# Layer 2's passes over the edges: two products in place of four for the neighbours' maxima, and a ring of 64 gathered chunks in place of 40

## The chip, the cores and the metric

The program runs on one core of a Trainium2 chip, in one launch. The metric is the device time of that launch in microseconds. The kernel before has a median of 2885.03 us over 3 runs (2883.11 to 2889.9).

## The reference

Four graph layers run one after the other on 3125 nodes of 128 features and 50000 edges sorted by their target: a weighted sum over neighbours (layer 0), a mean over neighbours (layer 1), two rounds of graph attention beside two rounds of a weighted graph convolution (layer 2), and a diffusion of nine steps (layer 3). Each is added to its input after a layer norm and a relu. The change lies in layer 2, whose attention is, cut to what matters:

```python
def _seg_softmax(logits, seg, n):
    m = jax.ops.segment_max(logits, seg, num_segments=n)
    z = jnp.exp(logits - m[seg])
    s = jax.ops.segment_sum(z, seg, num_segments=n)
    return z / jnp.maximum(s[seg], 1e-16)
...
        for h in range(W.shape[0]):
            Wh = x @ W[h]
            es = Wh @ a_src[h]
            ed = Wh @ a_dst[h]
            e = jax.nn.leaky_relu(es[src] + ed[dst], LRELU_ALPHA)
            att = _seg_softmax(e, dst, n)
            out = jax.ops.segment_sum(att[:, None] * Wh[src], dst, num_segments=n)
```

There are 8 heads. The maximum over all edges of one target is what the change's first half computes in another way; the rows fetched by `src` are what its second half buffers in another depth.

## The kernel before, in words

The kernel is written engine by engine: each stage is a set of functions `sp`, `act`, `pool`, `dve`, `pe`, which each issue their engine's instructions in the order written, and the engines meet by semaphores alone. A wait that is not yet met stops everything behind it on that engine.

Layer 2 has two passes over the edges, both from `layer2_edges(i, ...)`, with i = 0 and 1; between them lies `layer2_mid`. The 50000 edges make 392 chunks of 128, and 8 chunks make a batch, so a pass has 49 batches. For each chunk POOL issues one gather (`gather`, L229, a DMA by a list of indices), which fetches 128 rows of 264 words from a table in DRAM into a slot of the ring G. The ring has RB = 5 batches, 40 slots. The first 40 gathers of a pass go out without a wait; a later one, for chunk c, waits in `pool` until the sums of chunk c - 39 are done (`e2_mm`, which TensorE raises with L1800).

What a batch b needs is spread over several rounds p of ten steps q. The loops over p and q at the end of `dve`, `pe` and `act` are the written order. In round p:

- SP loads the batch's rows of the target's scores from `ed_table` (L1563, eight small loads) and its targets from `dst_flat` (L1567).
- VectorE makes the one-hot matrix of batch p (L1586, then a cast of the targets, L1591), the flags at which the target changes (L1601 to L1605), and the logits (L1621, L1623), which read the gathered rows.
- TensorE turns the one-hot (`turn`, L1745), ScalarE copies it out (`turned`, L1841), and TensorE looks the target's score up with it (`look_up`, L1752).
- TensorE turns the logits so that a (chunk, head) pair lies on a partition and the 128 edges along it (`turn_logits`, L1758); ScalarE copies (L1847). One round later VectorE scans them forward and backward (`scans`, L1631 and L1637). Now ML holds, for each edge, the maximum over its target's edges in the same chunk.
- A target may continue in the chunk before or after. Two rounds on, `exchange` carries the last column of ML to the next chunk and the first column to the one before: four products of 64x64 shift matrices, cut out of `wide`, with single columns (L1768 and L1770 into one column of a bank, L1771 and L1773 into the other). Two act within the batch, two on the batch beside it. It waits for the second scan of batch b + 1 (`e2_bw`). VectorE's `maxima` (L1645, L1649, L1651, L1655) take the result, wait for `e2_ex`, and subtract; ScalarE does the exponential (L1851), TensorE turns it back (L1780), ScalarE copies (L1857, L1865, L1866).
- VectorE multiplies the gathered rows of each chunk by their weights (`spread`, L1667 in the first pass, L1671 in the second), and TensorE sums each chunk (`sums`, L1794, L1795 and L1800 in the first pass; L1797, L1798 and L1800 in the second). ScalarE keeps what neighbouring groups share (L1873, L1874) and stores (L1885, L1888).

In the second pass `busy` (L1736) issues products that nobody reads between the sums, and the node stages of layer 3 are woven in (L2435 to L2525). In the first pass neither is there.

The lines that say how TensorE's order runs in a round are these; `sums_at` has eight of the ten steps, each with one chunk of batch p - 3 or p - 4:

```python
if c is not None:
    sums(c)
    busy(512, *(() if i and p >= min(nodes.begins) else (256,)))
...
if q == 1 and p < NBATCH:
    turn(p)
if q == 3 and 2 <= p < NBATCH + 2:
    exchange(p - 2)
if q == 4 and p < NBATCH:
    look_up(p)
```

## Time and profile before

| | |
|---|---|
| median of 3 runs | 2885.03 us (2883.11 to 2889.9) |
| the profiled execution's own time | 2872.26 us |
| its span, first to last instruction | 2870.1 us |
| TensorE products busy | 2371.9 us, 83% of the span |
| TensorE weight loads busy | 2038.0 us, 71% |
| VectorE busy | 1460.7 us, 51% |
| ScalarE busy | 1217.0 us, 42% |
| POOL busy | 1201.9 us, 42% |
| the 392 gathers of the first pass, of the second | 397.8 us, 398.7 us |

One execution of the program is profiled; its time lies 12.8 us under the median of the runs. Busy shares are averages over stages with different limits, so the stretches of the trace say more: the first pass lies at about 762 to 1425 us of the span, `layer2_mid` from there to about 1462, and the second pass to about 2190. What a releaser's name means: "remote" and "another core or an unknown queue" stand where a wait ended and the profile knows no instruction that ended then; "issue" is where it knows no wait. Records of matmuls carry a modelled end.

### The profile page before, as it was taken

To read this page: it belongs to the slowest core of one execution; us is meant where nothing else is said; L and a number is where in the kernel's file an instruction comes from. 1 tells how busy PE (TensorE), PEld (TensorE's weight loads), DVE (VectorE), ACT (ScalarE), POOL (GpSimd) and SP (SyncE) were. 2 spreads that over 40 slices of the span, in tenths; PEclk is the share of its full clock that TensorE was granted. 3 is DMA by queue.
4 is the path that set the end of the run, shared out by engine and by line. 5 is a ranking of instruction groups with operands and counts; after the bars stand their busy time and mean duration, and the time that the engine had idled before them with its cause. 6 is when DMAs were issued, how large, how long until landed. Compare 5 with 4: busy or idle time off the path is not lost.

```text
span 2870.1 us, 51094 instructions
## 1 busy us (share of the span) xinstructions
PE 2371.9 (83%) x12213; PEld 2038.0 (71%) x12278; DVE 1460.7 (51%) x6251; ACT 1217.0 (42%) x5361; POOL 1201.9 (42%) x1243
## 2 busy tenths in 40 slices
PE   2578778777448888888948989998898999999998
PEld 1456656655348877787935778887777988888887
DVE  4566666666435455455424555556663333333333
ACT  2455555555413333333322443444455444444443
POOL 3666565560256666666144666566623000000000
PEclk9985565568655555555569777578789999999999
DMA  3122222225323333333142333333335200000001
GB/s 85 51 76 64 84 85 84 85 83 144 109 79 91 93 91 91 90 93 97 36 115 72 89 96 86 89 94 90 96 130 203 68 26 23 23 23 23 23 23 56
DMA packets 190498, 226.66 MB, mean 79 GB/s; under 512 B 67087, under 2 KB 150488, under 8 KB 190072
## 3 DMA queue, kind: packets, MB, share of 16 engines
q0 software_dynamic: 50176, 131.74, 16.6%
q1 hardware_dynamic: 133214, 88.18, 10.4%
q10 hardware_dynamic: 6810, 3.40, 0.4%
q8 instruction: 110, 1.80, 0.2%
q14 instruction: 188, 1.54, 0.2%
HBM read 183.63 MB, written 39.54 MB: 78 GB/s over the span
## 4 chain that ended last, share of the span: by engine, by line
PE 63%; issue 12%; DVE 7%; another core or an unknown queue 7%; ACT 4%; SPq 1%; ACTq 1%; DMA 0%; POOL 0%; DVEq 0%; POOLq 0%
PE banks L2831 8%; PE banks L2827 8%; PE banks L1736 5%; PE banks L1797 4%; PE banks L887 4%; PE banks L1794 4%; PE banks L860 4%; PE banks L1795 4%; PE banks L863 3%; PE banks L1800 3%; PE banks L2833 2%; PE banks L2438 2%; PE banks L877 2%; PE banks L1798 2%
## 5 line engine op out<-in xcount | busy, mean ns | idle before, releaser
L229 POOL DMA_INDIRECT arena<-gat_table,arena x392 | 398.7, 1017 | 337.8 <-PE banks L1800 163.4
L229 POOL DMA_INDIRECT arena<-value_table,arena x392 | 397.8, 1015 | 329.2 <-DMA ed_table<-arena 112.7
L2827 PE MATMUL banks<-counts,u_parts 128*128 128x448 f32 x1323 | 491.7, 372 | 2.9 <-DVE u_parts L2960 2.9
L2831 PE MATMUL banks<-counts_even,u_parts 128*128 128x448 f32 x1323 | 486.4, 368 | 0.0
L229 POOL DMA_INDIRECT arena<-h_table,arena x392 | 375.8, 959 | 235.4 <-PE banks L863 136.1
L860 PE MATMUL banks<-arena 128*128 128x425 bf16 x392 | 202.5, 516 | 154.9 <-ACT arena L917 118.3
L3011 DVE CAST counts_even<-counts 128x448 fp32r<-128x448 bf16 x450 | 162.7, 389 | 304.1 <-PE banks L2831 275.6
L1794 PE MATMUL banks<-arena 128*128 128x17 f32 x784 | 227.7, 371 | 51.0 <-issue 32.0
L2827 PEld LDWEIGHTS banks<-counts,u_parts 128*128 128x128 f32 x1323 | 249.6, 189 | 24.0 <-ACT arena L2455 3.0
L2831 PEld LDWEIGHTS banks<-counts_even,u_parts 128*128 128x128 f32 x1323 | 249.8, 189 | 21.4 <-ACT counts_even L2935 0.3
L1794 PEld LDWEIGHTS banks<-arena 128*128 128x128 f32 x784 | 201.8, 318 | 59.5 <-issue 34.0
L863 PEld LDWEIGHTS banks<-arena 128*128 128x128 f32 x784 | 226.6, 300 | 8.2 <-issue 3.9
L1795 PE MATMUL banks<-arena 128*128 128x17 f32 x784 | 230.6, 375 | 0.0
L1797 PE MATMUL banks<-arena 128*128 128x136 f32 x784 | 208.5, 356 | 18.1 <-issue 14.8
L914 ACT ACTIVATE arena<-banks 128x400 f32 x392 | 209.5, 534 | 31.9 <-issue 20.0
L1795 PEld LDWEIGHTS banks<-arena 128*128 128x128 f32 x784 | 214.2, 333 | 0.0
L1885 ACT ACTIVATE arena<-banks 128x32 f32 (+1 forms) x784 | 187.7, 239 | 60.7 <-issue 39.2
L1736 PE MATMUL banks<-arena 128*128 128x512 bf16 (+1 forms) x540 | 208.2, 444 | 5.7 <-DMA ed_table<-arena 4.3
L2935 ACT ACTIVATE counts_even<-counts 128x896 fp32r<-128x896 bf16 x123 | 117.4, 954 | 207.5 <-PE banks L2831 194.7
L860 PEld LDWEIGHTS banks<-arena 128*128 128x128 bf16 x392 | 48.0, 122 | 216.4 <-ACT arena L917 149.9
L1873 ACT ACTIVATE arena<-banks 128x2 f32<-128x2 f32 (+1 forms) x262 | 45.5, 174 | 366.2 <-PE banks L1800 239.4
L1797 PEld LDWEIGHTS banks<-arena 128*128 128x128 f32 x784 | 169.7, 242 | 36.9 <-issue 18.9
(288 smaller groups left out, 5010.7 us busy)
## 6 DMA issues: line engine op xcount, KB each, us to landing
arena<-ed_table SPq DMA_DIRECT2D x784, 0.5 KB
arena<-turned_rows SPq DMA_DIRECT2D x27, 448.0 KB, 3.3
adj_rows<-arena SPq DMA_DIRECT2D x5, 2400.0 KB
counts<-adj_rows SPq DMA_DIRECT2D x1, 7200.0 KB, 20.3
adj_rows<-arena SPq DMA_DIRECT2D x4, 1600.0 KB, 7.9
arena<-h_table,arena POOLq DMA_INDIRECT x392
arena<-value_table,arena POOLq DMA_INDIRECT x392
arena<-gat_table,arena POOLq DMA_INDIRECT x392
```

What stands on the lines that cost most here:

```text
L229: return e.indirect_dma_start(into, None, table, bass.IndirectOffsetOnAxis(ap=index.bitcast(U32), axis=0))
L860: e.matmul(banks[:, c % RBANK, W1:CS], BY_LO[:, kx, :], BY_HI_D[:, kx, 0:CC], start=True, stop=True, skip_group_check=True)
L863: e.matmul(banks[:, c % RBANK, 0:W1], G[:, k, :], S[:, c // BC % 2, c % BC, :], start=False, stop=True, skip_group_check=True).then_inc(l0 ...
L914: e.activation(first.of(C, j), windows_in(j)[:, 1:, 0:WIN], ACT.Copy, scale=SMALL).then_inc(l0_counted, 1)
L1736: e.matmul(banks[:, 7, 0:n], identb, spare[:, 0:n], start=True, stop=True, skip_group_check=True)
L1794: e.matmul(pv[:, 0, :], rows[:, 0:D], OHF[k3][:, j, :], start=begins, stop=True, skip_group_check=True)
L1795: e.matmul(pv[:, 1, :], rows[:, D + H:], OHV[k3][:, j, :], start=False, stop=True, skip_group_check=True)
L1797: e.matmul(pv[:, 0:H, :], rows[:, 0:D], S[c % RS][:, 0:H, :], start=begins, stop=True, skip_group_check=True)
L1885: e.activation(first.of(acc, c), sums_in(c)[:, :, 0:WIN], ACT.Copy).then_inc(e2_acc, 1)
L2827: e.matmul(banks[:, 2 * r, 0:HALFW], weight, C_odd[:, w0:w0 + HALFW], start=start, stop=stop)
L2831: x = e.matmul(banks[:, 2 * r + 1, 0:HALFW], weight, tile(n), start=start, stop=stop)
L3011: e.tensor_copy(into, counts).then_inc(d_even_dve, 1)
```

## The change

There are two edits, both in `layer2_edges`, beside a line in `build` and one in `layer2_mid`.

The first changes `exchange`. A small tile ENDS of 128 partitions and 8 columns, cleared once a pass by VectorE, takes the first and the last column of ML of a batch: ScalarE copies the two columns twice (`ends`), onto partitions 0 to 63 for the batch itself and onto partitions 64 to 127, two columns off, for its neighbour. Then one column of ENDS holds what the batch and the one before it hand on, and `exchange` is two products over 128 partitions in place of four over 64. It waits for the copies of batch b + 1 (`e2_ends`) where it waited for the scan. `scans` waits for the copies in place of the exchange before it reuses a buffer.

The second makes the ring of the first pass 8 batches, 64 slots, and starts it lower in the arena, at `mid_end`; `layer2_mid` is told to stay below that. The second pass keeps 5 batches and its place.

```diff
+        mid_end = 9 * NP // 2
...
-            RB = 5
+            RB = 5 if i else 8
             RING = RB * BC
-            G = at(ring_at, [RING, row])
+            G = at(ring_at if i else mid_end, [RING, row])
...
+            R5 = 4
+            ENDS = space.get([2 * R5])
...
+            rows_before = lambda k: before(8, k)
...
-            rows0 = [16 * len(range(k, NC, L0_RING)) + 16 * BC * before(RB, k) for k in range(RB)]
+            rows0 = [16 * len(range(k, NC, L0_RING)) + 16 * BC * rows_before(k) for k in range(RB)]
...
+            def ends_beside(b):
+                k = 2 * b % (2 * R5)
+                return ENDS[64:P, k:k + 2]
+            def ends_own(b):
+                k = (2 * b + 2) % (2 * R5)
+                return ENDS[0:64, k:k + 2]
+            def to_next(b):
+                k = (2 * b + 1) % (2 * R5)
+                return ENDS[:, k:k + 1]
+            def to_former(b):
+                k = (2 * b + 2) % (2 * R5)
+                return ENDS[:, k:k + 1]
+            def first_and_last(b):
+                return ML[b % R4][:, 0:P:P - 1]
...
+                e.memset(ENDS, 0.0)
...
-                    if b >= R4 - 1:
-                        e.wait_ge(e2_ex, nb0 + b - R4 + 2)
                     if b >= R4:
+                        e.wait_ge(e2_ends, nb0 + b - R4 + 1)
                         e.wait_ge(e2_m2, nb0 + b - R4 + 1)
...
-                    e.wait_ge(e2_bw, nb0 + min(b + 2, NBATCH))
+                    e.wait_ge(e2_ends, nb0 + min(b + 2, NBATCH))
                     if b:
                         e.wait_ge(e2_m2, nb0 + b)
-                    e.matmul(o[:, 0:1], wide[0:64, P - H:P - H + 64], me[:, P - 1:P], start=True, stop=pr is None)
-                    if pr is not None:
-                        e.matmul(o[:, 0:1], wide[0:64, P + 64 - H:P + 128 - H], pr[:, P - 1:P], start=False, stop=True)
-                    x = e.matmul(o[:, 1:2], wide[0:64, P + H:P + H + 64], me[:, 0:1], start=True, stop=ne is None)
-                    if ne is not None:
-                        x = e.matmul(o[:, 1:2], wide[0:64, P - 64 + H:P + H], ne[:, 0:1], start=False, stop=True)
-                    x.then_inc(e2_ex, 1)
+                    e.matmul(o[:, 0:1], wide[:, P + 64 - H:P + 128 - H], to_next(b), start=True, stop=True)
+                    e.matmul(o[:, 1:2], wide[:, P + H:P + 64 + H], to_former(b), start=True, stop=True).then_inc(e2_ex, 1)
...
+                def ends(b):
+                    e.wait_ge(e2_zero, i + 1)
+                    e.wait_ge(e2_bw, nb0 + b + 1)
+                    if b >= R5 - 1:
+                        e.wait_ge(e2_ex, nb0 + b - R5 + 2)
+                    e.activation(ends_own(b), first_and_last(b), ACT.Copy)
+                    e.activation(ends_beside(b), first_and_last(b), ACT.Copy).then_inc(e2_ends, 1)
...
                         if q == 2 and p < NBATCH:
                             turned(p)
+                        if q == 2 and 1 <= p <= NBATCH:
+                            ends(p - 1)
...
-            space = Space(at, 2 * NP, ring_at)
+            space = Space(at, 2 * NP, mid_end)
```

In the order of the instructions this moves three things. POOL, around the first pass (`value_table`) and the second (`gat_table`), before:

```order
L229 DMA arena<-h_table,arena 128x128 [waits l0_summed] x382
L229 DMA arena<-value_table,arena 128x264 [waits adj_saved,tables_stored,node_stored0]
L229 DMA arena<-value_table,arena 128x264 x39
L229 DMA arena<-value_table,arena 128x264 [waits e2_mm] x352
L229 DMA arena<-gat_table,arena 128x264 [waits adj_saved,tables_stored]
```

and now:

```order
L230 DMA arena<-h_table,arena 128x128 [waits l0_summed] x382
L230 DMA arena<-value_table,arena 128x264 [waits adj_saved,tables_stored,node_stored0]
L230 DMA arena<-value_table,arena 128x264 x63
L230 DMA arena<-value_table,arena 128x264 [waits e2_mm] x328
L230 DMA arena<-gat_table,arena 128x264 [waits adj_saved,tables_stored]
```

63 gathers follow the first without a wait where 39 did, and 328 in place of 352 wait for a chunk's sums.

TensorE, in one round of the first pass, from `turn` over one chunk's sums and `exchange` to `look_up`, before:

```order
L1745 MATMUL banks<-arena 128x128 [waits e2_sum,e2_ot,e2_windows]
L1794 MATMUL banks<-arena 128x17 [waits e2_hi,gathered1,e2_spread]
L1795 MATMUL banks<-arena 128x17
L1800 MATMUL banks<-arena 27x17 [waits e2_split]
L1768 MATMUL banks<-arena 64x1 [waits e2_m2,e2_bw]
L1770 MATMUL banks<-arena 64x1
L1771 MATMUL banks<-arena 64x1
L1773 MATMUL banks<-arena 64x1
L1794 MATMUL banks<-arena 128x17 [waits e2_hi,gathered1,e2_spread]
L1795 MATMUL banks<-arena 128x17
L1800 MATMUL banks<-arena 27x17 [waits e2_split]
L1752 MATMUL banks<-arena 128x64 [waits e2_sum,e2_bd,e2_ot]
```

and now, with `turn` at L1773, the sums at L1814 to L1820, `exchange` at L1793 and L1794 and `look_up` at L1780:

```order
L1773 MATMUL banks<-arena 128x128 [waits e2_sum,e2_ot,e2_windows]
L1814 MATMUL banks<-arena 128x17 [waits e2_hi,gathered1,e2_spread]
L1815 MATMUL banks<-arena 128x17
L1820 MATMUL banks<-arena 27x17 [waits e2_split]
L1793 MATMUL banks<-arena 64x1 [waits e2_m2,e2_ends]
L1794 MATMUL banks<-arena 64x1
L1814 MATMUL banks<-arena 128x17 [waits e2_hi,gathered1,e2_spread]
L1815 MATMUL banks<-arena 128x17
L1820 MATMUL banks<-arena 27x17 [waits e2_split]
L1780 MATMUL banks<-arena 128x64 [waits e2_sum,e2_bd,e2_ot]
```

Two products are gone, and the wait of the first one left is for ScalarE's copies, `e2_ends`, not for VectorE's scan, `e2_bw`.

ScalarE, in the same round, now (L1861 is `turned`, L1874 and L1875 are `ends`, L1913 and L1916 store sums):

```order
L1916 ACTIVATE arena<-banks 27x16
L1861 ACTIVATE arena<-banks 128x128 [waits e2_edm,e2_turned]
L1874 ACTIVATE arena<-arena 64x2 [waits e2_ex,e2_bw,e2_zero]
L1875 ACTIVATE arena<-arena 64x2
L1913 ISA [waits e2_acc,e2_shared]
L1913 ACTIVATE arena<-banks 128x2x16
```

The copies stand right behind `turned`, so TensorE's `exchange` now waits for what TensorE's own `turn` released one chunk of sums earlier. 98 batches have two such copies each; before, a store followed `turned`.

## Rows read from the trace of the kernel before

**Rows 1.** The page's chain of waits that ended last, shares by engine.
```profile
PE 63%; issue 12%; DVE 7%; another core or an unknown queue 7%; ACT 4%; SPq 1%; ACTq 1%; DMA 0%; POOL 0%; DVEq 0%; POOLq 0%
```

**Rows 2.** Busy time by stretch: first pass (three stretches), second pass (two).
```profile
core 0: us, PE busy (x) PEld busy (x) DVE busy (x) ACT busy (x) POOL busy (x), PEclk, DMA share, GB/s
763.70:814.10 50.40, 3.01 (x9) 1.58 (x9) 4.35 (x22) 3.59 (x9) 38.40 (x40) 0.50 0.41 107
...
840.00:1361.00 521.00, 445.16 (x2218) 412.80 (x2217) 266.48 (x1399) 161.46 (x1182) 340.67 (x334) 0.50 0.34 91
1372.00:1403.00 31.00, 31.00 (x157) 29.07 (x156) 17.32 (x92) 10.73 (x81) 4.79 (x5) 0.50 0.11 28
1462.00:1512.30 50.30, 15.84 (x52) 6.44 (x54) 1.37 (x7) 1.99 (x4) 37.83 (x40) 0.64 0.40 107
1573.00:2121.00 548.00, 495.87 (x2935) 427.70 (x2987) 319.88 (x1551) 238.37 (x1381) 339.27 (x332) 0.74 0.34 90
```

**Rows 3.** Timeline of one exchange and its maxima: start, length, what [idle before <-releaser].
```profile
1012.28 0.37 PE L1768 MATMUL banks<-arena 64*64 64x1 f32 x2
...
1013.23 0.61 PE L1794 MATMUL banks<-arena 128*128 128x17 f32 x2
...
1015.72 0.95 POOL L229 DMA_INDIRECT arena<-value_table,arena  x1 [0.31 <-issue]
...
1017.98 0.35 DVE L1649 SCALAR_TENSOR_TENSOR arena<-arena,banks 64x128 f32<-64x128 f32 x1 [6.29 <-remote]
...
1019.29 0.61 PE L1794 MATMUL banks<-arena 128*128 128x17 f32 x2 [2.29 <-DVE arena L1667]
```

**Rows 4.** Waits in the first pass: us in total, times, longest.
```profile
DVE arena L1649 <- remote: 187.7, 39, 7.2
...
ACT arena L1841 <- remote: 53.7, 21, 4.0
```

**Rows 5.** Timeline of the second pass's train: a look-up and its logits.
```profile
1484.91 0.69 PE L1752 MATMUL banks<-arena 128*128 128x64 f32 x2 [11.10 <-issue]
...
1514.99 0.23 DVE L1621 TENSOR_TENSOR arena<-banks,arena 128x64 f32<-128x64 f32 x1 [45.05 <-remote]
```

**Rows 6.** Timeline of SP's row loads of batches 0 and 2, first pass.
```profile
764.51 3.86 SPq L1563 DMA_DIRECT2D arena<-ed_table  x8
...
786.71 29.03 SPq L1563 DMA_DIRECT2D arena<-ed_table  x8
```

**Rows 7.** Timeline: the first pass's first sum and the 41st gather.
```profile
827.29 0.61 PE L1794 MATMUL banks<-arena 128*128 128x17 f32 x2 [5.16 <-DVE arena L1667]
...
829.38 0.94 POOL L229 DMA_INDIRECT arena<-value_table,arena  x1 [15.33 <-PE banks L1800]
```

**Rows 8.** Waits from 815 to 830, just behind the first pass's train.
```profile
PE banks L1768 <- issue: 27.9, 1, 27.9
...
DVE arena L1591 <- DMA arena<-dst_flat: 7.5, 1, 7.5
```

**Rows 9.** Busy time of L1800 alone (one a sum) in the steady stretch.
```profile
840.00:1361.00 521.00, 65.47 (x335) 33.50 (x335) 0.50 0.34 91
```

**Rows 10.** Groups of the first pass: two of ScalarE's copies; busy us, mean ns.
```profile
L1874 ACT ACTIVATE arena<-banks 27x1 f32<-27x1 f32 x131 | 19.1, 146 | 0.0
...
L1866 ACT ACTIVATE arena<-arena 128x72 bf16<-128x72 f32 x49 | 12.6, 258 | 0.0
```

**Rows 11.** Timeline of a round in which the turned one-hot is copied late.
```profile
1185.11 0.29 PE L1745 MATMUL banks<-arena 128*128 128x128 bf16 x1
...
1186.23 0.37 PE L1768 MATMUL banks<-arena 64*64 64x1 f32 x2
...
1188.42 0.28 ACT L1841 ACTIVATE arena<-banks 128x128 f32<-128x128 bf16 x1 [1.34 <-remote]
```

**Rows 12.** Waits in the second pass.
```profile
ACT arena L1841 <- remote: 58.0, 18, 5.3
```

**Rows 13.** Groups: half a product of the exchange, first pass, then second.
```profile
L1770 PE MATMUL banks<-arena 64*64 64x1 f32 x96 | 16.7, 242 | 0.0
...
L1770 PE MATMUL banks<-arena 64*64 64x1 f32 x96 | 12.8, 201 | 0.0
```

More of the change, by code:

```diff
@@ L1472, in build @@
         e2_sum, e2_z, e2_zt, e2_ztc, e2_fw, e2_bw = sem("e2_sum"), sem("e2_z"), sem("e2_zt"), sem("e2_ztc"), sem("e2_fw"), sem("e2_bw")
-        e2_ex, e2_m1, e2_m2, e2_less, e2_exp, e2_back, e2_a = (sem(f"e2_{k}") for k in ("ex", "m1", "m2", "less", "exp", "back", "a"))
+        e2_ends, e2_ex, e2_m1, e2_m2, e2_less, e2_exp, e2_back, e2_a = (sem(f"e2_{k}") for k in ("ends", "ex", "m1", "m2", "less", "exp", "back", "a"))
         e2_spread, e2_mm, e2_kept, e2_shared, e2_acc, e2_sacc = (sem(f"e2_{k}") for k in ("spread", "mm", "kept", "shared", "acc", "sacc"))
@@ L1760, in exchange @@
                 def exchange(b):
-                    me = ML[b % R4]
-                    pr = ML[(b - 1) % R4] if b else None
-                    ne = ML[(b + 1) % R4] if b < NBATCH - 1 else None
                     o = banks[0:64, 3, 0:2]
-                    e.wait_ge(e2_bw, nb0 + min(b + 2, NBATCH))
+                    e.wait_ge(e2_ends, nb0 + min(b + 2, NBATCH))
                     if b:
                         e.wait_ge(e2_m2, nb0 + b)
-                    e.matmul(o[:, 0:1], wide[0:64, P - H:P - H + 64], me[:, P - 1:P], start=True, stop=pr is None)
-                    if pr is not None:
-                        e.matmul(o[:, 0:1], wide[0:64, P + 64 - H:P + 128 - H], pr[:, P - 1:P], start=False, stop=True)
-                    x = e.matmul(o[:, 1:2], wide[0:64, P + H:P + H + 64], me[:, 0:1], start=True, stop=ne is None)
-                    if ne is not None:
-                        x = e.matmul(o[:, 1:2], wide[0:64, P - 64 + H:P + H], ne[:, 0:1], start=False, stop=True)
-                    x.then_inc(e2_ex, 1)
+                    e.matmul(o[:, 0:1], wide[:, P + 64 - H:P + 128 - H], to_next(b), start=True, stop=True)
+                    e.matmul(o[:, 1:2], wide[:, P + H:P + 64 + H], to_former(b), start=True, stop=True).then_inc(e2_ex, 1)
                 def turn_back(b):
```

## Prediction

> **What bounds the kernel now.** I read the chain of waits first. TensorE holds 63% of it, and 7% ends on "another core or an unknown queue" [rows 1]; with a single core that label asks for an explanation. Next come the busy times by stretch [rows 2]. Layer 2's first pass has three regimes there. While POOL issues its first 40 gathers in one train (763.7 to 814.1), TensorE is busy 3.0 us of 50.4. In the steady stretch (840 to 1361), with 334 gathers in it, TensorE is busy 445.16 us of 521.00, so 75.8 us are idle. From 1372 on, after nearly the last gather, TensorE is busy 31.00 us of 31.00. The granted clock is 0.50, the lower level of 1.2 GHz, in all of them, so the clock does not tell them apart; the gathers do.
>
> What a gather does to the others is seen in the timeline. The exchange of one batch begins on TensorE at 1012.28 and is over by 1013.23, when the next sum is issued; VectorE's maxima, whose other waits were long over, begin at 1017.98, released by "remote" [rows 3]. In between POOL issues three gathers, the last at 1015.72 and 0.95 long. So a finished TensorE instruction becomes visible only some 1.3 us after the gathers pause (1017.98 against 1015.72 + 0.95), and TensorE then stands 2.29 us before the next sum. In the first pass 39 of 49 maxima wait so, 187.7 us in all [rows 4]. The second pass's train shows it at its worst: a look-up issued at 1484.91 releases the logits at 1514.99, 2.7 us after the train's end, and TensorE was busy 15.8 us of 50.3, fillers among them [rows 2, 5]. SP's row loads suffer too: 8 issues take 3.86 us at first, 29.03 us deep in the train [rows 6].
>
> **The ring of 64, start.** 24 more gathers no longer wait for a sum. The train's spacing is 50.40 / 40 = 1.26 us, so it ends 24 x 1.26 = 30.2 us later, near 844 [rows 2]; the next gather waits for the first sum, as the one at 829.38 does now [rows 7]. In the second half of the old train nothing moved: TensorE stood 27.9 us before the first exchange, which came just after the train [rows 8]. After the train VectorE waited 7.5 us more for destination rows [rows 8]; the longer train has room for those loads even at 29.03 / 8 = 3.6 us an issue, so this part is not lost again: 30.2 - 7.5 = **+22.7 us**. Bounds: 0, if the pipeline's start goes on under the train as it did in the first half; +30.2, if nothing does. The Trainium skill ("DMA: Bandwidth & Descriptors", Rules for kernel authors) advises to issue a DMA early, compute, and wait late, because the fixed cost then overlaps. By that rule this term would be 0 and the sum below -2.6; the trace does not agree, with 3.0 us of products in 50.4 us of early gathers.
>
> **The ring of 64, end.** The last gather is issued 24 sums, three batches, earlier. Idle per sum in the steady stretch is 75.8 / 335 = 0.226 us [rows 2, 9], and without gathers it is none: 24 x 0.226 = **-5.4 us**. In the steady stretch itself a gather still follows each finished sum one for one; deeper buffers change no count there, so 0.
>
> **Exchange on TensorE.** Four products become two. Four take 1013.23 - 1012.28 = 0.95 us [rows 3]; a product over 128 rows instead of 64 is not in the trace, and since the loads of 64 columns stay, I take half: 0.47 us a batch (bounds 0 and 0.95). In 8 batches behind the last gather, 5 old and 3 new, TensorE is the bound and the saving counts whole: 8 x 0.47 = **-3.8 us**.
>
> **Exchange's new wait.** It waited for VectorE's second scan and the last maxima. Now two copies on ScalarE stand between, queued behind the copy of the turned one-hot (L1841), which needs a TensorE result of the same round. A copy is not shown at 64x2; the nearest are 146 ns (27x1) and 258 ns (128x72) [rows 10]; I take 0.35 us for both, overlapping (bounds 0.2 and 0.52). Behind them on ScalarE are the stores of sums, which nobody awaits at once; behind exchange on TensorE are the sums, the look-up and everything else. Where the turned copy comes promptly this costs nothing. Where it is late: turn issued 1185.11, exchange begun 1186.23, copy begun 1188.42 [rows 11]; the new exchange could begin at 1188.42 + 0.28 + 0.35 = 1189.05, 2.8 us later. By the waits on "remote" this happens in 21 batches of the first pass and 18 of the second [rows 4, 12]: 59 and 50 us. Part is idle that TensorE has anyway: the look-up waits for the same copy, and the sums behind wait for the late maxima. I set half the idle against it: 75.8 / 2 = 38 in the first pass, (548.00 - 495.87) / 2 = 26 in the second [rows 2]. The shorter exchange takes off 0.47 x 41 = 19.3, and, scaled by 201 to 242 ns a product half [rows 13], 0.39 x 49 = 19.1. First pass 59 - 38 - 19.3 = **+1.7**; second 50 - 26 - 19.1 = **+4.9**. Bounds over both: -38.4, all waits covered; +109, nothing covered and nothing saved.
>
> ScalarE's 196 copies at 0.2 to 0.52 us a pair, 20 to 51 us in all, lie beside TensorE on an engine busy 161 us of 521 [rows 2]; were that cover gone, they would cost just this. One more clear on VectorE a pass, ahead of the first batch and under the train, and the scans' freed wait for an exchange two batches back, count nothing.
>
> **Sum.** 22.7 - 5.4 - 3.8 + 1.7 + 4.9 = +20.1 us on the profiled execution's 2872.26, so 2892. That execution lies 12.8 us under the median of the runs shown, 2885.03; on the median I forecast **2905 us**, slower by 0.7%. What a measurement of this kernel can tell from no change is about 0.2%, 5.8 us.
>
> **Rivals.**
> Rival 1, faster: TensorE's instruction count decides. Place: the exchange in both passes; price: 0.47 and 0.39 us a batch, no new wait, -38.4. For it: TensorE is busy 445 of 521 and 496 of 548 us [rows 2]. Against it: the maxima wait 187.7 us for a result that is done. It decides once no more than 38.4 - 13.5 = 24.9 us of late copies stay uncovered, 9 of the 39 at 2.8 us; 13.5 is what the ring costs with the 8 batches taken off. Time, with all covered: 2885 + 22.7 - 5.4 - 3.8 - 38.4 = 2860.
>
> Rival 2, faster still: the waits named "remote" are gathered rows that land late, and fetching further ahead ends them. Then no train cost, and the 328 gathered sums run at the free rate: -328 x 0.226 = -74, less 3.8, plus the 6.6 of the new wait: 2814. Against it: maxima read no gathered row, and the look-up [rows 5] neither.
>
> Rival 3, slower: the late copy is not covered. +59 + 50 - 38.4 in place of +6.6: 2885 + 13.5 + 70.6 = 2969. For it: the wait stands ahead of all of TensorE's queue. Against it: late maxima already leave it idle afterwards.
>
> Rival 4, no change: the 24 gathers cost nothing because the start goes on beneath them, as the fronts of two batches did in the train's first 24 us (up to 27.9 us before the first exchange [rows 8]). Against it: the stand of 27.9 us in the second half. -5.4 - 3.8 + 6.6 = -2.6: 2882. The rule cited above from the Trainium skill would make it this one.
>
> **Chances.** Forecast 0.55 (2885 to 2930), rival 1 0.15, rival 2 0.05, rival 3 0.10, rival 4 0.15. Faster by over 0.2%: 0.15 + 0.05, 0.05 of rival 4 and 0.02 of the forecast's spread, 0.27. Within 0.2%: 0.10 of rival 4 and 0.04, 0.14. Slower: 0.59. The range 2850 to 2950 holds the forecast and rivals 1 and 4; rivals 2 and 3 are left out. The forecast's own range is 2885 to 2930.
>
> **What would show it.** Right: POOL's first train in the first pass is 64 long and ends near 844; the first sum (827.29 now [rows 7]) comes at about 850; the stretch after the last gather is three batches longer; the exchange takes about 0.5 us and, where the turned copy is late, begins right behind ScalarE's copies; the steady stretch keeps 1.55 us a sum within 0.05. Wrong: first sums before 835; a steady stretch under 1.45 us a sum (rival 1 or 2) or over 1.65 (rival 3); a second pass that moves by more than 20 us either way.

## The result and the profile after

The changed kernel's median is 2917.51 us over 18 runs (2905.71 to 2935.75); the kernel before has 2894.87 us over 18, the three of the first timing among them. The ratio is 1.0083 with a 95% interval of 1.006 to 1.0105: slower by 0.8%. Here and below a ratio is estimated without a kernel's slow runs, those over 1.5% above its fastest, and need not equal the quotient of two medians; where it is turned into us, it is taken of before's median. The profiled execution of the changed kernel has a span of 2915.4 us. That of before (span 2870.1 us, time 2872.26) was quicker than any of the 18 runs, so the difference of the two profiles overstates the change by some 20 us; I come back to where those lie.

The chain of waits of the changed kernel, shares by engine, beside [rows 1]:

```profile
PE 66%; issue 13%; ACT 5%; DVE 5%; another core or an unknown queue 5%; ACTq 2%; SPq 2%; DMA 1%; POOL 1%; DVEq 0%; POOLq 0%
```

"Another core or an unknown queue" lost 2 points, TensorE gained 3. The busy times by stretch answer to [rows 2]: the first pass's train, its steady stretch, the stretch behind the last gather, then the second pass's train and the second pass from its first to its last sum.

```profile
core 0: us, PE busy (x) PEld busy (x) DVE busy (x) ACT busy (x) POOL busy (x), PEclk, DMA share, GB/s
763.70:845.00 81.30, 5.22 (x18) 3.00 (x18) 7.89 (x38) 6.05 (x20) 60.86 (x64) 0.50 0.41 108
870.00:1361.00 491.00, 404.43 (x1941) 373.58 (x1941) 253.13 (x1324) 167.75 (x1201) 321.41 (x317) 0.50 0.34 92
1363.90:1441.00 77.10, 76.96 (x369) 72.02 (x369) 40.48 (x213) 30.59 (x227) 0.00 (x0) 0.50 0.09 24
1481.00:1531.00 50.00, 18.58 (x62) 7.54 (x64) 3.09 (x17) 1.99 (x4) 37.45 (x40) 0.65 0.39 106
1557.00:2201.00 644.00, 578.10 (x3250) 499.40 (x3311) 360.98 (x1748) 289.93 (x1661) 358.38 (x352) 0.73 0.33 91
```

The train has 64 gathers in place of 40, and TensorE is busy 5.2 us of 81.3 in it. The steady stretch is what it was: 491.00 us for 317 sums, 1.549 us each, against 521.00 / 335 = 1.555 before [rows 2, 9]. Behind the last gather TensorE is busy all the time, now for 64 sums.

The timeline at the end of the train, with VectorE's cast of the targets (L1620), the first sum (L1814), the exchange (L1793, L1794) and the 65th gather; it answers to [rows 3, 7]:

```profile
842.90 0.95 POOL L230 DMA_INDIRECT arena<-value_table,arena  x1 [0.30 <-issue]
853.15 0.70 SPq L1595 DMA_DIRECT2D arena<-dst_flat  x1
853.65 0.22 DVE L1620 CAST arena<-arena 64x130 f32<-64x130 int32 x1 [30.68 <-DMA arena<-dst_flat]
854.34 0.61 PE L1814 MATMUL banks<-arena 128*128 128x17 f32 x2 [30.22 <-issue]
...
856.08 0.38 PE L1793 MATMUL banks<-arena 128*64 128x1 f32 x2
856.32 0.35 PE L1794 MATMUL banks<-arena 128*64 128x1 f32 x2
856.43 0.94 POOL L230 DMA_INDIRECT arena<-value_table,arena  x1 [12.57 <-PE banks L1820]
856.60 0.61 PE L1814 MATMUL banks<-arena 128*128 128x17 f32 x2
```

The first sum comes at 854.34; before it came at 827.29 [rows 7]. That is 27.05 us. The exchange takes 856.60 - 856.08 = 0.52 us. SP's queue in the same stretch shows why the first sum was so late, row loads of batches 0, 2 and 3, to be held against [rows 6]:

```profile
764.54 3.86 SPq L1591 DMA_DIRECT2D arena<-ed_table  x8
...
790.32 27.58 SPq L1591 DMA_DIRECT2D arena<-ed_table  x8
...
827.00 26.15 SPq L1591 DMA_DIRECT2D arena<-ed_table  x8
853.15 0.70 SPq L1595 DMA_DIRECT2D arena<-dst_flat  x1
```

Before, the loads of batch 3 began at 820.70, behind the train, and took 3.79 us. Now they begin under it and take 26.15, and the targets for which VectorE waits are issued behind them; the weighting of rows that the first sum needs stands behind that wait in VectorE's order.

The waits of the first pass behind the train, beside [rows 4]: VectorE's maxima (L1677 now), TensorE's exchange (L1793) and ScalarE's copy of the turned one-hot (L1861):

```profile
DVE arena L1677 <- remote: 90.5, 21, 7.1
...
PE banks L1793 <- issue: 45.6, 21, 4.2
...
ACT arena L1861 <- remote: 41.2, 13, 4.3
...
DVE arena L1677 <- issue: 35.2, 13, 4.6
DVE arena L1677 <- PE banks L1794: 34.4, 14, 3.9
```

The maxima wait 90.5 us on "remote" in place of 187.7, but under all names 160.1 us in place of 203.4 (before, 15.7 us came under other names): 43 us less. On the other side TensorE now waits 45.6 us at the exchange, a wait that is not among the 60 longest of the same stretch before. So a wait of about that size moved from VectorE to TensorE, and the time for a sum did not change.

### The profile page after: what moved, and what is told of

The parts are those of the page before. It is cut to its first block, busy times and chain, and to the rows that moved or that the text cites. A ratio compares the mean times of both kernels' runs of the same rounds, so it can differ in the third digit from the quotient of the medians.

```text
span 2915.4 us, 50620 instructions
## 1 busy us (share of the span) xinstructions
PE 2363.3 (81%) x11829; PEld 2031.6 (70%) x11894; DVE 1460.2 (50%) x6253; ACT 1256.2 (43%) x5557; POOL 1194.7 (41%) x1243
## 4 chain that ended last, share of the span: by engine, by line
PE 66%; issue 13%; ACT 5%; DVE 5%; another core or an unknown queue 5%; ACTq 2%; SPq 2%; DMA 1%; POOL 1%; DVEq 0%; POOLq 0%
PE banks L2861 8%; PE banks L2857 8%; PE banks L1764 5%; PE banks L1814 5%; PE banks L1817 5%; PE banks L1815 5%; PE banks L861 4%; PE banks L888 3%; PE banks L864 3%; PE banks L1820 3%; PE banks L2863 2%; PE banks L2468 2%; PE banks L1818 2%; PE banks L878 2%
## 5 line engine op out<-in xcount | busy, mean ns | idle before, releaser
L1814 PE MATMUL banks<-arena 128*128 128x17 f32 x784 | 227.3, 371 | 51.2 <-issue 42.2
L1814 PEld LDWEIGHTS banks<-arena 128*128 128x128 f32 x784 | 201.5, 318 | 59.1 <-issue 43.8
L864 PEld LDWEIGHTS banks<-arena 128*128 128x128 f32 x784 | 227.5, 301 | 7.9 <-issue 3.8
L1817 PE MATMUL banks<-arena 128*128 128x136 f32 x784 | 219.2, 372 | 10.7 <-issue 10.0
L1764 PE MATMUL banks<-arena 128*128 128x512 bf16 (+1 forms) x540 | 216.2, 459 | 5.6 <-DMA ed_table<-arena 4.4
L1913 ACT ACTIVATE arena<-banks 128x32 f32 (+1 forms) x784 | 187.4, 239 | 62.9 <-issue 40.3
L1815 PEld LDWEIGHTS banks<-arena 128*128 128x128 f32 x784 | 214.2, 333 | 0.0
L1817 PEld LDWEIGHTS banks<-arena 128*128 128x128 f32 x784 | 182.1, 257 | 24.5 <-issue 7.8
```

The source lines that it names most:

```text
L864: e.matmul(banks[:, c % RBANK, 0:W1], G[:, k, :], S[:, c // BC % 2, c % BC, :], start=False, stop=True, skip_group_check=True).then_inc(l0 ...
L1764: e.matmul(banks[:, 7, 0:n], identb, spare[:, 0:n], start=True, stop=True, skip_group_check=True)
L1814: e.matmul(pv[:, 0, :], rows[:, 0:D], OHF[k3][:, j, :], start=begins, stop=True, skip_group_check=True)
L1815: e.matmul(pv[:, 1, :], rows[:, D + H:], OHV[k3][:, j, :], start=False, stop=True, skip_group_check=True)
L1817: e.matmul(pv[:, 0:H, :], rows[:, 0:D], S[c % RS][:, 0:H, :], start=begins, stop=True, skip_group_check=True)
L1913: e.activation(first.of(acc, c), sums_in(c)[:, :, 0:WIN], ACT.Copy).then_inc(e2_acc, 1)
```

## The experiments

For each kernel, first the time against the kernel before that ran beside it on the same chip, then four times from its one profile: from a pass's first gather to its first sum, and from its first to its last sum (a sum counted at its last product). For the plain loads the first load stands for the first gather (SP's comes 10.95 us behind its first load of the pass). "Paced" and "ahead" are told below.

| kernel | ratio (95%) | pass 1: start | sums | pass 2: start | sums |
|---|---|---|---|---|---|
| before | | 65.1 | 592.4 | 73.6 | 619.7 |
| the change | 1.0083 (1.006 to 1.0105) | 92.2 | 585.0 | 75.6 | 643.3 |
| ring of 64 alone | 1.0074 (1.005 to 1.0098) | 92.1 | 591.2 | 76.4 | 633.5 |
| exchange alone | 0.9998 (0.9968 to 1.0027) | 65.2 | 588.4 | 75.0 | 635.6 |
| change, paced | 1.0047 (1.0007 to 1.0086) | 40.5 | 640.2 | 44.5 | 658.2 |
| before, paced | 0.9924 (0.9898 to 0.9951) | 40.3 | 616.3 | 43.4 | 662.9 |
| exchange, ahead | 0.9954 (0.9921 to 0.9987) | 65.2 | 590.0 | 75.1 | 631.9 |
| rows by SP | 0.967 (0.9635 to 0.9705) | 28.5 | 510.6 | 75.1 | 638.3 |
| ring of 32 | 0.9957 (0.9934 to 0.9979) | 55.8 | 599.3 | 63.1 | 648.3 |
| exchange twice | 1.0036 (1.0015 to 1.0058) | 66.1 | 601.2 | 76.5 | 654.2 |
| rows by POOL | 0.9599 (0.9549 to 0.9649) | 27.8 | 510.0 | 75.4 | 636.5 |
| ring of 32, ahead | 0.9932 (0.9903 to 0.9961) | 55.3 | 592.1 | 65.7 | 629.8 |
| ring of 32, ahead, paced | 0.9876 (0.9828 to 0.9924) | 40.6 | 594.5 | 43.3 | 645.0 |
| ring of 40, ahead, paced | 0.9928 (0.99 to 0.9957) | 40.4 | 598.9 | 43.4 | 628.0 |

### The two edits apart

The ring of 64 alone:

```diff
-            RB = 5
+            RB = 5 if i else 8
...
-            G = at(ring_at, [RING, row])
+            G = at(ring_at if i else mid_end, [RING, row])
```

> The ring of 64 in the first pass alone, the exchange as before. Theory (the long train delays the first sum, and three batches more run free at the end): first sum 22 to 28 us later than before, the way from the first to the last sum 3 to 7 us shorter, second pass unmoved within 5; +15 to +24 us in all. Rival 'the second pass's train or the copies make the loss, the gathers at the start cost nothing': -6 to 0 us. Rival 'late gathered rows': -60 us or more.

Measured: slower by 0.74%, 21.4 us on before's 2895.74 there. In the profile the first sum is 27.0 us later, as expected; the sums take 1.2 us less, under the 3 to 7 expected, and the second pass moved by more than the 5 us allowed, of which more below. The two products with ScalarE's copies alone, ring of 40:

```diff
-            RB = 5 if i else 8
+            RB = 5
...
-            G = at(ring_at if i else mid_end, [RING, row])
+            G = at(ring_at, [RING, row])
```

> Two products and ScalarE's copies alone, ring of 40 in both passes. Theory (shorter exchange and new wait nearly cancel): -4 to +5 us; first sum where it was before within 2 us; steady stretch 1.55 us a sum within 0.02. Rival 'late copies uncovered', as the second pass's +24 us in the profile of the change hints: +20 us or more, most of it in the second pass. Rival 'TensorE's instruction count decides': -25 to -38 us.

Measured: 0.9998, that is between 9 us faster and 8 us slower. So the ring makes the loss, as far as these intervals tell (1.0074 alone, 1.0083 with the exchange). Rival 3 (the late copy is not covered, +84 us with the ring's 13.5) and rival 1 (the count of products, faster) both needed the exchange to count; it does not.

The second pass, which neither the ring nor a plain load in the first pass touches, needs a word. It took 23.6 us longer in the profile of the change. Here are the busy times of four kernels over that stretch, first to last sum; before:

```profile
1536.00:2156.00 620.00, 565.24 (x3437) 483.46 (x3499) 361.20 (x1747) 270.87 (x1569) 360.83 (x352) 0.77 0.34 95
```

the ring of 64 alone:

```profile
1566.00:2200.00 634.00, 582.72 (x3438) 500.49 (x3498) 359.46 (x1749) 270.74 (x1569) 356.18 (x352) 0.74 0.34 93
```

the kernel with the first pass's rows loaded by SP (below):

```profile
1429.00:2067.00 638.00, 583.03 (x3432) 502.62 (x3493) 360.79 (x1747) 271.01 (x1569) 359.16 (x352) 0.74 0.33 92
```

In these three the second pass is the same code. It took 620, 634 and 638 us at granted clocks (the column behind the five busy times) of 0.77, 0.74 and 0.74; the change took 644 at 0.73. The same products are slower: TensorE is busy 582.72 us in place of 565.24 for as many of them. So a difference in time of under some 20 us in the second pass of single profiles can't be put down to an edit.

TensorE's idle time there, the stretch less its busy time, depends less on the clock, and it does show the exchange. It is 54.8, 51.3 and 55.0 us in these three, and 49.7 and 56.4 in the ring of 32 and in before, paced (rows by POOL and the last three kernels of the table are left out here: their profiles record 62 products more in this pass). In the change it is 644.00 - 578.10 = 65.9, so 11 of its 23.6 us are idle and 13 are longer busy, with fewer products at a lower clock. The exchange alone, then the same with ScalarE's copies placed ahead (below):

```profile
1534.00:2170.00 636.00, 558.13 (x3247) 482.69 (x3308) 360.00 (x1747) 289.04 (x1661) 357.73 (x352) 0.76 0.34 92
...
1534.00:2166.00 632.00, 567.12 (x3244) 486.80 (x3305) 361.35 (x1749) 284.79 (x1660) 361.72 (x352) 0.75 0.34 93
```

Idle 77.9 and 64.9 us. At the exchange TensorE waits 50.0 us in the first, the figure that the prediction put on the new wait in this pass, 33.9 in the change and 4.5 with the copies ahead. So the new wait does add idle time in the second pass, 11 to 24 us in these profiles, and the saved products take some busy time off; what is left of the two there is not shown.

### Pacing the first train

If the train holds the start back, a train with pauses should not. The gathers of a batch wait for the logits of the batch before, for the batches that fill the ring:

```diff
                 for b in range(NBATCH):
+                    if 1 <= b < RB:
+                        e.wait_ge(e2_z, nb0 + b)
                     for c in range(BC * b, BC * b + BC):
```

On the change:

> The change, with POOL's first train paced: the gathers of batch b (1 up to the ring's depth) wait for the logits of batch b-1, in both passes. Theory (the train withholds TensorE's results and slows SP's loads): first sum of the first pass near 800 to 815 instead of 856, of the second pass 15 to 30 us earlier than in the change; 40 to 80 us under the change. Rival 'the start takes as long as its own chain of steps': first sum within 10 us of before's 827 and no gain in the second pass. Rival 'gathers are needed early': slower than the change, since gathers start later.

On the kernel before:

> The kernel before with the same pacing and nothing else, ring of 40. Theory: first sum of the first pass near 800 to 815 instead of 827, of the second pass near 1505 to 1520 instead of 1536, nothing lost later: 25 to 55 us under the kernel before. Rival 'the start takes as long as its own chain of steps': within 6 us of before. Rival 'gathers are needed early': slower by 5 to 20 us.

Both halves are seen. The first sums come as the theory had it: 40 us behind the first gather in place of 65 and 92 in the first pass, 43 to 45 in place of 74 to 76 in the second. But "nothing lost later" was wrong. In the paced kernel before, the first pass's sums take 616.3 us in place of 592.4, so of 24.8 us won 23.9 are given back, 18.0 of them in the first 20 sums (47.5 us to the 21st in place of 29.5). By the ratio 0.76% is left, 22 us, and 16 between the medians: less than the 25 to 55 expected. In the paced change the first pass's sums take 640.2 us, and its 1.0047 is hardly better than the change. The busy times of that kernel show where, three stretches of its first pass:

```profile
802.80:861.00 58.20, 41.06 (x197) 37.90 (x197) 25.57 (x134) 14.79 (x103) 36.81 (x37) 0.50 0.34 90
866.00:912.00 46.00, 6.35 (x29) 5.56 (x29) 3.50 (x18) 1.58 (x13) 29.40 (x32) 0.50 0.35 96
912.00:1360.00 448.00, 365.05 (x1749) 336.95 (x1750) 228.79 (x1197) 152.00 (x1095) 289.22 (x289) 0.50 0.35 91
```

and the longest waits of the middle one, those of ScalarE's copy of shared sums (L1903) and of VectorE's maxima (L1679) and logits (L1652):

```profile
ACT arena L1903 <- remote: 35.1, 2, 24.0
DVE arena L1679 <- issue: 29.6, 1, 29.6
...
DVE arena L1652 <- remote: 16.9, 1, 16.9
```

The pacing ends with the ring's eighth batch. By then sums were running, and each set a slot free while POOL filled one: some 30 slots were still empty, and POOL went on to fill them with no wait between two gathers. TensorE was busy 6.35 us of 46. It is the train over again, 60 us after the first sum, with rows fetched well ahead. So a train stops TensorE in the middle of a pass as it does at the start, and the theory is amended: every slot that is filled back to back costs up to the 1.25 us of its gather, at the start or later.

### What the gathers do: their traffic, or the gathers themselves

The first pass's 392 gathers become 392 plain loads of 128 rows, in order, from the same table. Both kernels leave out the list of source nodes, so their results are not the reference's. First issued by SP, behind its own loads of the next batch:

```diff
+                def plain_rows(b):
+                    for c in range(BC * b, BC * b + BC):
+                        if c >= RING:
+                            e.wait_ge(e2_mm, nc0 + c - RING + 1)
+                        k = c % (N // P)
+                        e.dma_start(G[:, c % RING, :], table[k * P:(k + 1) * P, :]).then_inc(of_rows[b % RB], 16)
...
+                    if not i and b:
+                        plain_rows(b - 1)
```

> The kernel before, with the first pass's 392 gathers replaced by 392 plain loads of as many rows (128 x 264 words) that SP issues; POOL issues nothing there, the traffic stays. It computes the first pass with rows in order, not by the source nodes. Theory (POOL's back-to-back gathers withhold TensorE's results): first sum 30 to 45 us after the first load instead of 65, steady sums at 1.30 to 1.40 us instead of 1.55; first pass 75 to 110 us shorter, 2785 to 2820 us. Rival 'the rows' traffic does it': first pass within 15 us of before. Rival 'SP's issues become the bound' (17 to a batch at 0.5 us, 8.5 us of 12): steady sums at 1.5 us or more, with SP busy throughout.

Then issued by POOL, in the place of the gathers:

```diff
-                        gather(e, G[:, c % RING, :], table, SRC[:, c:c + 1]).then_inc(of_rows[b % RB], 16)
+                        k = c % (N // P)
+                        x = gather(e, G[:, c % RING, :], table, SRC[:, c:c + 1]) if i else e.dma_start(G[:, c % RING, :], table[k * P:(k + 1) * P, :])
+                        x.then_inc(of_rows[b % RB], 16)
```

> The kernel before, the first pass's rows loaded in order by plain transfers as in the run by SP, but issued by POOL. It computes the first pass with rows in order. Theory in its wide form (whatever POOL issues back to back withholds TensorE's results): first pass within 25 us of before. In its narrow form (only transfers by a list of indices do): first pass 80 to 110 us shorter, as with SP. Rival 'SP's plain loads were fast only because rows lie in order': also 80 to 110 us shorter, so this run parts POOL from the rest only if it stays slow.

The busy times with SP's loads, at the start and in the steady stretch:

```profile
764.00:814.00 50.00, 18.27 (x88) 15.38 (x88) 16.85 (x82) 8.10 (x37) 0.00 (x0) 0.50 0.36 100
840.00:1300.00 460.00, 460.00 (x2323) 431.75 (x2321) 275.00 (x1441) 169.67 (x1240) 0.00 (x0) 0.50 0.39 107
```

and with POOL's, where the first row begins 10.5 us behind the first load:

```profile
764.00:814.00 50.00, 38.09 (x190) 34.29 (x191) 28.95 (x146) 15.29 (x91) 24.72 (x46) 0.50 0.49 136
814.00:1264.00 450.00, 450.00 (x2271) 422.29 (x2271) 272.77 (x1430) 165.15 (x1211) 179.73 (x327) 0.50 0.39 107
```

TensorE is now busy 460 us of 460, and 450 of 450: it is the bound, as it never was beside the gathers. The traffic is no less, 107 GB/s against 91 [rows 2], so it is not the traffic. At the start POOL put out 40 of the plain loads in one train, as it did the gathers, and the first sum's last product came 27.8 us after the first load, at 781.23; the timeline's row:

```profile
753.46 21.45 POOL L1545 DMA_DIRECT2D arena<-value_table  x40 [107.98 <-DMA ed_table<-arena]
```

The sums take 510.6 and 510.0 us in place of 592.4, and the ratios are 3.3% and 4.0% under before; with SP's loads that is 2790.04 us, inside the theory's range, and with POOL's it is the theory's narrow form. What SP shows, POOL shows too, so it is not enough that POOL issues a transfer to hold results back: these gathers do, and these plain loads do not. They differ in more than the list of indices, though: the plain loads take their rows in order, and POOL puts one out in 21.45 / 40 = 0.54 us where a gather takes 1.25. Which of the three matters is not shown. The kernel with SP's loads also helps to say what is held back. Its last product of a sum, alone, from 810 to 1300:

```profile
810.00:1300.00 490.00, 73.27 (x375) 37.50 (x375) 0.50 0.39 108
```

That is 73.27 / 375 = 195 ns, and 490 / 375 = 1.307 us a sum. Before, beside the gathers, the same product took 65.47 / 335 = 195 ns [rows 9]. By the profile, which models the ends of products, they are as quick. What differs is when their semaphores go up, and the traces record many of these moments (not all). Before, from 840 to 1361, 460 of TensorE's semaphore updates are recorded; they come a median of 0.71 us, and up to 5.86 us, after the recorded end of the product that makes them. From 1380 to 1420, behind the last gather, all 42 come within 0.01 us. In the steady stretches of the two kernels with plain loads all 566 and all 556 do. VectorE's and ScalarE's come within 0.01 us in the median, beside the gathers too. In the exchange of [rows 3] the last product ended at 1013.30, and its semaphore went up at 1017.96; those of the look-up and of three sums issued behind it followed within 0.25 us. So beside the gathers TensorE goes on issuing, and its updates come late and in bunches. As the ends are modelled, whether the products themselves finish late is not shown.

The Trainium skill ("SBUF — State Buffer", Who interferes with whom) says of access to SBUF that "DMA never contends with a compute engine". The runs agree as far as the recorded products go, 195 ns beside the gathers and without them; what the gathers cost, 82 us of sums in one pass, is in the waits.

### A ring of 32

> The kernel before with 4 batches (32 slots) in both passes. Theory (each slot of the ring is filled once in back-to-back gathers, and 24 slots more cost 21 us, 0.9 us a slot): 16 slots fewer over both passes, 8 to 20 us under before, first sums about 10 us earlier in each pass. Rival 'depth is needed, rows come too late with 32': slower by 10 us or more, with waits on gathered rows in the steady stretch. Rival 'the ring of 64 cost something else than its gathers': within 6 us.

```diff
-            RB = 5
+            RB = 4
```

Measured: 0.9957, 12.4 us on 2893.49, for 16 slots fewer over both passes: 0.8 us a slot. The ring of 64 cost 21.4 / 24 = 0.9 us a slot. Both are near one price from either side of 40, as the theory had it, and 32 slots are enough: the start is 9.3 and 10.5 us shorter, and of that the first pass's sums lose 6.9.

### The exchange's products and its wait

If the products count, twice as many should cost:

```diff
+                    e.matmul(o[:, 0:1], wide[0:64, P - H:P - H + 64], me[:, P - 1:P], start=True, stop=pr is None)
...
+                        x = e.matmul(o[:, 1:2], wide[0:64, P - 64 + H:P + H], ne[:, 0:1], start=False, stop=True)
```

> The kernel before with the exchange's four products issued twice, with the same result. If TensorE's count of products decides in both passes: 0.95 us a batch in the first and 0.8 in the second, 75 to 90 us slower. Theory (TensorE is the bound only part of the time, half of it as the prediction took): 10 to 45 us slower. Rival 'wholly hidden behind the withheld results': within 8 us of before.

Measured: 1.0036, 10.4 us (4 to 17), at the lower edge of the theory's 10 to 45 and far from the 75 to 90 of the count. The first pass's sums take 601.2 us, 8.8 more, for 49 x 0.95 = 46.6 us of products: a fifth of their price. TensorE's busy time from the first sum to the last shows where the rest went, before, doubled, with the exchange alone, and with that and the copies ahead:

```profile
829.10:1421.50 592.40, 516.28 (x2569) 479.41 (x2568) 300.85 (x1580) 185.90 (x1364) 359.38 (x352) 0.50 0.33 87
...
834.70:1436.00 601.30, 553.99 (x2951) 519.51 (x2950) 301.52 (x1580) 189.16 (x1364) 360.49 (x352) 0.50 0.32 86
...
829.60:1418.00 588.40, 496.53 (x2379) 459.15 (x2378) 302.38 (x1580) 203.36 (x1456) 356.76 (x352) 0.50 0.33 88
...
829.80:1419.80 590.00, 497.84 (x2379) 459.49 (x2378) 302.02 (x1580) 201.76 (x1456) 357.44 (x352) 0.50 0.33 88
```

Busy rose by 37.7 us and idle fell from 76.1 to 47.3; with two products in place of four busy fell by 19.8 and idle rose to 91.9. Something else sets the pace, and most of what TensorE does more or less goes into its idle time; on the medians the doubling shows less still, an eighth of some 85 us of products in both passes. The other edit takes away the wait. ScalarE copies the two columns before the turned one-hot:

```diff
+                        if q == 2 and 1 <= p <= NBATCH:
+                            ends(p - 1)
                         if q == 2 and p < NBATCH:
                             turned(p)
-                        if q == 2 and 1 <= p <= NBATCH:
-                            ends(p - 1)
```

> The exchange change alone (ring of 40), ScalarE's two copies placed ahead of the copy of the turned one-hot, so that the exchange waits for VectorE's scan and 0.35 us of copies but no longer for a TensorE result of its own round. The prediction's balance (the new wait costs about 45 us, the two products saved give 38 to 45 back): 25 to 45 us under the kernel before. Rival 'neither the products nor the wait lie on the path, since the exchange's result is held back by the gathers either way': within 8 us of before. Rival 'late copies uncovered': 50 us or more under before.

The waits of the first pass in the kernel with the exchange alone:

```profile
DVE arena L1677 <- remote: 97.4, 21, 6.6
...
PE banks L1793 <- issue: 46.3, 24, 3.5
...
PE banks L1793 <- ACT arena L1875: 2.3, 3, 1.3
```

and with the copies ahead:

```profile
DVE arena L1677 <- remote: 116.8, 29, 6.7
...
PE banks L1793 <- issue: 5.1, 4, 2.8
PE banks L1793 <- ACT arena L1875: 4.9, 4, 2.3
```

The exchange's wait falls from 48.6 to 10.0 us, as it should. The first pass's sums take 590.0 us in place of 588.4. So the 38.6 us lay on no path there; the maxima behind still wait on "remote", 116.8 us now. The ratio is 0.46% under before, 13 us, half of the least that the prediction's balance asked for and above the 8 of the rival that neither lies on the path. Whether that is the order of the copies or chance is open: its interval (0.9921 to 0.9987) overlaps that of the exchange alone (0.9968 to 1.0027). If it is the order, the gain lies in the second pass, where idle time is 64.9 us in place of 77.9.

### Together

Three kernels on one chip put together what seemed to gain:

> The exchange change with the copies ahead of the turned one-hot, and a ring of 32 in both passes. If the two gains (12.5 and 15 us on the medians) are both real and add: 20 to 35 us under before. Rival 'the copies' gain was chance, as the first passes of the two exchange kernels differ by 2 us only': 8 to 18 us under before, as the ring of 32 alone.

> The same with the first train paced by batches (the gathers of batch b wait for the logits of batch b-1). If pacing's gain (16 us) adds: 35 to 50 us under before. Theory (each slot is filled once, and the pause it costs comes later if not at first, as the first pass of the paced kernel took 656.6 us from first gather to last sum where before took 657.6): no better than without pacing, within 8 us of it.

> The exchange change with the copies ahead, ring of 40, paced. If pacing and the order of the copies add: 25 to 40 us under before. Theory (pacing mostly shifts the pauses): 10 to 20 us under.

The ring of 32 with the copies ahead gained 0.68% by the ratio, 19.5 us, at the lower edge of the first case and just beyond the second, and 25.3 us between the medians, inside the first; it does not settle what the copies' place is worth. With pacing besides it is 0.9876 (0.9828 to 0.9924), 2835.37 us beside 2873.87: the lowest ratio of the kernels that compute what the reference does, and better than before and the change. That is 36 us by the ratio and 38.5 between the medians, the case of gains that add (35 to 50), and not the theory's, which was wrong here: pacing is worth 13 us between the two medians, against its "within 8 us", though the intervals still touch. In the first pass of the profiles it is 55.3 + 592.1 against 40.6 + 594.5, 12.3 us. The busy times of its start and its steady stretch:

```profile
752.50:803.00 50.50, 12.51 (x53) 9.63 (x53) 12.91 (x61) 6.87 (x25) 32.83 (x35) 0.50 0.38 94
840.00:1361.00 521.00, 435.06 (x2082) 401.29 (x2081) 271.83 (x1419) 178.34 (x1292) 342.19 (x334) 0.50 0.36 94
```

TensorE is busy 12.5 us in the first 50 in place of 3.0. With 32 slots POOL has nearly caught up when the ring is full (40 gathers and 10 sums issued 60 us after the first gather), so no second train follows: the sums take 594.5 us, where the ring of 40 paced on the kernel before took 616.3. The same ring of 40 with the copies ahead took 598.9 and gained 0.72%, 21 us (19 between the medians), where the theory said 10 to 20 and gains that add 25 to 40.

The first 20 sums, in which alone the pacing acts, say more than the whole. With 40 slots they take 18.0 us longer paced than not (47.5 and 29.5) and, with the copies ahead, 19.5 us (46.7 and 27.2), of some 24.8 won at the start; with 32 slots 6.7 us (34.6 and 27.9), of 14.7 won. So a pass keeps 5 to 8 us. From the 21st sum to the last the two paced kernels with 40 slots differ from their partners without pacing by +5.9 us (568.8 and 562.9) and -10.6 us (552.2 and 562.8), though the pacing does nothing there. So a difference of some 10 us between the sums of two single profiles, such as the 8.8 of the doubling, can be chance.

## Why the prediction came out as it did

The forecast was slower by 0.7%, and 0.83% was measured. On the absolute time, 2905 against 2917.51, 9.8 us are that the kernel before has a median of 2894.87 us over 18 runs and had 2885.03 over the first three. That the size comes so near is in part luck, as the terms show.

**The ring's start, +22.7.** It measured +27.05 in the change and +27.0 in the ring alone. The train of 64 ended at 842.90 + 0.95 = 843.85 as forecast, and the 24 gathers took 1.256 us each (79.10 us over 63). The step that failed is "the longer train has room for those loads", by which 7.5 us were not to be lost again. The train also took in the next batch's loads; they took 26.15 us, and VectorE waited for the targets behind them until 853.65. Of the 7.5 us only 30.2 - 27.05, some 3, were saved.

**The ring's end, -5.4.** The stretch behind the last gather is three batches longer, as forecast. In the ring alone the sums of the whole pass took 1.2 us less than before, in the change 3.4 less than in the exchange alone; profiles of one execution do not part -5.4 from these. The free time of a sum, on which the term rests, was bounded from a 31 us stretch; the kernels without gathers show 1.307 us.

**The exchange, -3.8, and its wait, +1.7 and +4.9.** Their net, near nothing, is what the exchange alone shows (-9 to +8 us). In the first pass that was luck: both terms in it were mis-sized. I counted the saved products whole, 0.47 us a batch, and of the wait the 59 - 38 = 21 us that idle time would not cover. The doubled products show a fifth of their length or less, and the wait, taken away, shows nothing. They cancel because both vanish in idle time that something else sets; that it is the gathers' hold on TensorE's results is the reading that fits, but no run here doubled the products without gathers. In the second pass the exchange alone shows the wait of 50 us and some 23 of added idle time, near the 24 that I had (77.9 against 50 to 56 us), the change 34 and some 11; whether the saved products pay for it as forecast is hidden by the clock.

**The second pass.** I had named a move of more than 20 us a sign of error. It moved by 23.6 in the profile, but the same code moved by 13.8 and 18.6 in two other kernels. The bound was drawn too tight for a stretch whose clock changes between executions. About half of the 23.6 is idle time at the new exchange, the rest goes with the clock.

**The rivals.** Rival 1 (count of products) falls by the exchange alone and by the doubling. Rival 2 (rows that land late) falls with the ring of 64 and with the paced change, whose rows lay far ahead while TensorE stood; yet its price, a pass at the free rate, is near what plain loads gave (82 us of sums against the 74 I had). Rival 3 (uncovered copies) falls by the exchange alone. Rival 4 (early gathers cost nothing) falls by the ring alone, 1.0074. With it goes, here, the rule that the prediction quotes from the Trainium skill ("DMA: Bandwidth & Descriptors", Rules for kernel authors), to issue a DMA early: 24 earlier gathers cost 21 us, and 16 that came later gained 12.

## What to carry to other kernels

When a wait ends on "remote" or on "issue" though the work waited for is long done, look at what POOL issued in the meantime, and take the indexed gathers out of one pass to see their whole price: here 82 us of 592 in the sums. A deeper buffer for such gathers is not free early work, since every slot is filled once, back to back; give it as few slots as the pipeline needs and space the first ones by the work that they feed. And before pricing an added wait or a saved product by its length, double it or take it away: beside a stall of another cause, most of either costs nothing.

## What the runs showed of the hardware that was not expected

- Beside gathers by a list of indices (0.95 us on POOL, one every 1.25 us) TensorE's semaphore updates come late, 0.71 us in the median and up to 5.86 in the steady stretch, while the recorded products stay at 195 ns and VectorE's and ScalarE's updates come within 0.01 us in the median. In a train it is tens of us: the look-up of [rows 5] ended at 1485.60 and released the logits at 1514.99, and ScalarE's copy of shared sums waited 24.0 us in the middle of the paced change. There an earlier copy of ScalarE got its result at 874.43 while POOL went on, so a pause of the gathers is not always needed, as the prediction had it.
- SP's issues are slower beside gathers too: eight small loads took 26.15 to 29.03 us deep in a train, 6.81 in the steady stretch (at 1012.10) and 3.79 to 3.86 with no gather beside them.
- Plain loads of as many rows, from POOL as from SP, did neither; under POOL's train of 40 of them eight loads of SP took 3.82 to 4.24 us. What in the gather does it is open: the list of indices, the order of the rows or POOL's longer work on each; a gather of rows in order, or of fewer or shorter rows, was not tried.
- The second pass's granted clock differs between executions of the same code, 0.74 to 0.77 on the mean, and its time with it, 620 to 638 us from the first sum to the last.
